# Layer-norm statistics of the steady batches by bn_stats in quarters on VectorE

**Profile.** How to read it: one execution, slowest core, us unless ns; L and a number is a source line. 1 busy time by engine, 2 the same in 40 slices (tenths; PEclk the granted TensorE clock), 3 DMA queues, 4 the chain that set the end, 5 groups by cost and what they waited for, 6 DMA issues and landing times.

```text
span 650.3 us, 9289 instructions
## 1 busy us (share of the span) xinstructions
PE 596.7 (92%) x2926; PEld 377.7 (58%) x2926; DVE 365.5 (56%) x866; ACT 332.7 (51%) x537; POOL 317.6 (49%) x369
## 2 busy tenths in 40 slices
PE   0477889989999999999999999999999999999998
PEld 0354544556666566655666566655666566655566
DVE  5576746884457635674357625674357625477222
ACT  5222334445664565455664465445664565445555
POOL 5775453586526843576526853576614520143011
PEclk9997999999999999999999999999999999999999
DMA  6553455105531345106530345206530235200211
GB/s 86 69 120 98 126 117 117 29 6 141 135 65 16 69 105 147 34 10 140 131 70 14 72 97 145 43 9 136 129 76 10 57 83 141 45 17 17 82 34 49
DMA packets 52721, 50.16 MB, mean 77 GB/s; under 512 B 26114, under 2 KB 37186, under 8 KB 52674
## 3 DMA queue, kind: packets, MB, share of 16 engines
q1 hardware_dynamic: 48578, 45.37, 27.0%
q0 software_dynamic: 4096, 4.20, 7.5%
HBM read 7.47 MB, written 4.19 MB: 18 GB/s over the span
## 4 chain that ended last, share of the span: by engine, by line
PE 82%; DVE 8%; issue 4%; DVEq 2%; ACT 2%; POOL 2%; DMA 0%; ACTq 0%; POOLq 0%
PE Y L727 19%; PE S L708 10%; PE S L709 9%; PE F L824 8%; PE M L782 8%; PE S L782 5%; PE T L753 5%; PE F L829 4%; PE F L802 4%; PE T L758 2%; PE F L810 2%; DVE pm L1024 2%; POOL G L492 1%; DVEq L940 1%; DVE M L1021 1%
## 5 line engine op out<-in xcount | busy, mean ns | idle before, releaser
L626 ACT ACTIVATE prob<-S 128x1024 f32<-128x1024 f32 (+2 forms) x160 | 143.3, 896 | 155.4 <-PE S L709 152.8
L727 PE MATMUL Y<-prob,X 128*64 128x512 f32 (+3 forms) x640 | 159.2, 555 | 0.0
L492 POOL DMA_INDIRECT G<-in_table,rows_all x128 | 126.8, 991 | 32.8 <-issue 24.9
L708 PE MATMUL S<-Q,K 128*128 128x512 f32 (+1 forms) x320 | 129.1, 408 | 11.5 <-DVE pm L1024 4.5
L709 PE MATMUL S<-Q,K 128*128 128x512 f32 (+1 forms) x320 | 116.2, 367 | 0.0
L1024 DVE TENSOR_REDUCE pm<-S 128x1 f32<-128x512 f32 x104 | 70.3, 686 | 42.0 <-PE S L782 41.7
L1024 DVE TENSOR_REDUCE pm<-M 128x1 f32<-128x512 f32 x88 | 60.7, 690 | 57.4 <-PE M L782 57.0
L708 PEld LDWEIGHTS S<-Q,K 128*128 128x128 f32 x320 | 60.6, 189 | 34.6 <-issue 20.4
L782 PEld LDWEIGHTS M<-K,Q 128*128 128x128 f32 x145 | 27.4, 189 | 85.9 <-DVE pm L1024 38.4
L782 PE MATMUL M<-K,Q 128*128 128x512 f32 (+2 forms) x145 | 68.3, 471 | 0.8 <-DVE pm L1024 0.8
L613 ACT ACTIVATE hid<-F,wexp 128x256 f32<-128x256 f32 x112 | 46.9, 470 | 39.7 <-PE F L824 39.5
(11 more groups left out here) (144 smaller groups left out, 832.1 us busy)
## 6 DMA issues: line engine op xcount, KB each, us to landing
K<-QKh SPq DMA_DIRECT2D x64, 128.0 KB, 2.4
Q<-QKh SPq DMA_DIRECT2D x64, 128.0 KB, 2.4
wexp<-experts SPq DMA_DIRECT2D x60, 129.0 KB, 2.1
K<-QKl SPq DMA_DIRECT2D x32, 128.0 KB, 2.4
Q<-QKl SPq DMA_DIRECT2D x32, 128.0 KB, 2.5
H<-G SPq DMA_DIRECT2D x8, 512.0 KB, 3.3
out<-O SPq DMA_DIRECT2D x32, 128.0 KB, 1.9
G<-in_table,rows_all POOLq DMA_INDIRECT x128, 3.7
```

Source lines behind the costliest of these rows:

```text
L492: nc.gpsimd.indirect_dma_start(out=G[nb % 2][:, t, :], out_offset=None, in_=table_rows, in_offset=bass.IndirectOffsetOnAxis(ap=rows_all[:, ...
L626: nc.scalar.activation(prob[s % PBUF][:, first:end], S[s % 2][:, first:end], ACT.Exp).then_inc(p_ready, 1)
L708: nc.tensor.matmul(dst, K1[par][:, ks], Q1[par][:, qs], start=True, stop=False)
L727: ins = nc.tensor.matmul(Y[D * half:D * half + D, q0:q0 + w], X[par][:, part[0], :], prob[s % PBUF][:, col:col + w], start=first and not ( ...
```

**Starting point.**

| | before |
|---|---|
| median of 3 runs | 652.0 us |
| the profiled execution | 652.11 us |
| its span | 650.3 us |
| TensorE matmul busy | 596.7 us (92%) |
| VectorE busy | 365.5 us (56%) |
| ScalarE busy | 332.7 us (51%) |
| GpSimd busy | 317.6 us (49%) |
| chain that ended last | TensorE 82%, VectorE 8%, issue 4%, VectorE queue 2% |

**Task.**

```python
def _layernorm(x, axis=-1, eps=1e-05):
    m = jnp.mean(x, axis=axis, keepdims=True)
    v = jnp.var(x, axis=axis, keepdims=True)
    return (x - m) / jnp.sqrt(v + eps)

h = table[:, 3*64:4*64][ids]                 # 8 x 2048 x 64
h = h + attention(_layernorm(h))             # causal, head size 64, rope on 16 values
h = h + ffn(_layernorm(h))                   # 64 -> 128, 2 layers with expert by token group, -> 64
```

**Change tried.** The mean and the variance of a steady batch's two norms now come from bn_stats and bn_aggr on VectorE, one instruction of each per tile, a quarter of a batch (4 tiles) at a time. For the first norm the quarters stand at steps 17, 18, 19 and 0, for the second at steps 10 and 12 of the batch's own iteration and 1 and 2 of the next. The squares on ScalarE are gone. GpSimd centres and takes the power by halves, and the product of the second norm stands at step 4 instead of 6.

```diff
@@ -358,10 +356,14 @@
 
             return (b, par, s - lag) if s >= lag else (b - 1, 1 - par, s - lag + NS)
 
-        def normalised(b, s, stage):
-
-            nb = b + 1 if stage == "x" else b + 2
-            return nb if 2 <= nb < BATCH and s == {"sum": 17, "square": 18, "var": 19, "x": 2}[stage] else None
+        def in_queue(nb):
+
+            return 2 <= nb < BATCH
+
+        def spread_at(b, s):
+
+            found = [(b + 2, c) for at, c in ((17, 0), (18, 1), (19, 2)) if at == s] + [(b + 1, 3) for at in (0,) if at == s]
+            return [(nb, c) for nb, c in found if in_queue(nb)]
 
         def is_it(b, n):
 
@@ -501,16 +503,13 @@
                 nc.gpsimd.tensor_tensor(st[:, 5, tiles], st[:, 4, tiles], lnc[:, 0:1].broadcast_to([P, TPB]),
                                         ALU.pow).then_inc(first_rstd, 1)
 
-            def centre(n, src):
-
-                nc.gpsimd.tensor_tensor(xn[n][:, :, :], src, stat[n][:, 1, :].unsqueeze(2).broadcast_to([P, TILES, D]),
-                                ALU.subtract).then_inc(ln_xc[n], 1)
-
-            def deviation(n, tiles):
-
-                st = stat[n]
-                return nc.gpsimd.tensor_tensor(st[:, 5, tiles], st[:, 4, tiles],
-                                               lnc[:, 0:1].broadcast_to([P, tiles.stop - tiles.start]), ALU.pow)
+            def centre_half(n, src, h):
+
+                some, wide = slice(TILES // 2 * h, TILES // 2 * h + TILES // 2), [P, TILES // 2, D]
+                nc.gpsimd.tensor_tensor(xn[n][:, some, :], src[:, some, :], mv[n][:, some, 0:1].broadcast_to(wide),
+                                        ALU.subtract)
+                nc.gpsimd.tensor_tensor(stat[n][:, 5, some], stat[n][:, 4, some],
+                                        lnc[:, 0:1].broadcast_to([P, TILES // 2]), ALU.pow).then_inc(ln_rstd[n], 1)
 
             def normalise(n, dst):
 
@@ -546,23 +545,27 @@
                     cut(cb, cs)
                 if b == 0 and s in ROWS_AT:
                     first_deviation(1, ROWS_AT.index(s))
-                nb = normalised(b, s, "x")
-                if nb:
-                    pool.wait_ge(ln_rstd[0], nb - 1)
-                    if due(NS * (nb - 1)):
-                        pool.wait_ge(p_used, NS * (nb - 1))
-                    normalise(0, X[nb % 2][:, :, 0:D - 1])
+                if s == 2 and in_queue(b + 1):
+                    pool.wait_ge(ln_rstd[0], 2 * b)
+                    pool.wait_ge(p_used, NS * b)
+                    normalise(0, X[(b + 1) % 2][:, :, 0:D - 1])
+                for at, nb, h in ((19, b + 2, 0), (0, b + 1, 1)):
+                    if s == at and in_queue(nb):
+                        pool.wait_ge(ln_var[0], 2 * nb - 3 + h)
+                        if nb == 2 and h == 0:
+                            pool.wait_ge(first_x, 2 * BLOCKS)
+                        centre_half(0, G[nb % 2], h)
+                if s == 16 and attends and not is_it(b, 7):
+                    pool.wait_ge(ln_var[1], 2 * b + 1)
+                    if due(b):
+                        pool.wait_ge(ln_l, b)
+                    centre_half(1, H1[par], 0)
                 if s == 3 and before and not is_last(b):
-                    pool.wait_ge(ln_sum[1], b)
-                    centre(1, H1[1 - par][:, :, :])
-                nb = normalised(b, s, "sum")
-                if nb:
-                    pool.wait_ge(ln_sum[0], nb - 1)
-                    centre(0, G[nb % 2][:, :, :])
-                nb = normalised(b, s, "var")
-                if nb:
-                    pool.wait_ge(ln_var[0], nb - 1)
-                    deviation(0, slice(0, TILES)).then_inc(ln_rstd[0], 1)
+                    pool.wait_ge(ln_var[1], 2 * b)
+                    centre_half(1, H1[1 - par], 1)
+                if s == 4 and before and not is_last(b):
+                    pool.wait_ge(ln_rstd[1], 2 * b)
+                    normalise(1, xn[1][:, :, :])
                 for (k, c, nb) in t_events(b, s):
                     if k == "proj" and nb > 0:
                         pool.wait_ge(t_free, t_before("proj", c, nb)[0] + 1)
@@ -574,11 +577,6 @@
                         nc.gpsimd.tensor_tensor(rt[:, 0], r, cos, ALU.mult).then_inc(turned, 1)
                         pool.wait_ge(turned, 4 * (nb - 1) + c + 1)
                         nc.gpsimd.tensor_tensor(r, rt[:, 0], rt[:, 1], ALU.add).then_inc(roped, 1)
-                if s == 6 and before and not is_last(b):
-                    pool.wait_ge(ln_var[1], b)
-                    deviation(1, slice(0, TILES)).then_inc(ln_rstd[1], 1)
-                    pool.wait_ge(ln_rstd[1], b)
-                    normalise(1, xn[1][:, :, :])
                 if s == 1 and looks:
                     pool.wait_ge(hres_in, 16 * (b + 1))
                 if looks and 1 <= s <= TILES:
@@ -662,19 +660,9 @@
                                 ins = relu(h[:, cols], bank[:, cols],
                                            w[:, r, 2 * HID + layer:2 * HID + layer + 1])
                         ins.then_inc(l_free if is_last(b) else f_free, 1)
-                if s == 4 and before and not is_last(b):
-                    act.wait_ge(ln_xc[1], b)
-                    act.wait_ge(ln_x[0], b if prepares else BATCH - 2)
-                    nc.scalar.activation(xn[0][:, :, :], xn[1][:, :, :], ACT.Square).then_inc(ln_sq[1], 1)
                 if s == 8 and before and not is_last(b):
                     act.wait_ge(ln_x[1], b)
                     nc.scalar.activation(X2s[:, :, 0:D], xn[1][:, :, :], ACT.Copy).then_inc(ln_h, 1)
-                nb = normalised(b, s, "square")
-                if nb:
-                    act.wait_ge(ln_xc[0], nb - 1)
-                    if due(nb - 2):
-                        act.wait_ge(ln_l, nb - 2)
-                    nc.scalar.activation(xn[1][:, :, :], xn[0][:, :, :], ACT.Square).then_inc(ln_sq[0], 1)
             run(prologue, step)
 
         @block.tensor
@@ -933,15 +921,19 @@
                     if part == N_EXPERTS // 2:
                         ins.then_inc(ready, 1)
 
-            def sums(n, which, src):
-
-                v, st = nc.vector, stat[n]
-                v.tensor_reduce(st[:, 2 * which, :], src, AX.X, ALU.add)
-                v.drain()
-                if which == 0:
-                    v.tensor_scalar(st[:, 1, :], st[:, 0, :], 1.0 / D, None, ALU.mult).then_inc(ln_sum[n], 1)
-                else:
-                    v.tensor_scalar(st[:, 4, :], st[:, 2, :], 1.0 / D, EPS, ALU.mult, ALU.add).then_inc(ln_var[n], 1)
+            def spread(n, src, c):
+
+                v, tiles = nc.vector, range(TPB * c, TPB * c + TPB)
+                v.drain()
+                for t in tiles:
+                    v.bn_stats(moments[:, t, :], src[:, t, :])
+                v.drain()
+                for t in tiles:
+                    v.bn_aggr(mv[n][:, t, :], moments[:, t, :])
+                if c % 2:
+                    half = slice(TPB * (c - 1), TPB * (c + 1))
+                    v.drain()
+                    v.tensor_scalar(stat[n][:, 4, half], mv[n][:, half, 1], EPS, None, ALU.add).then_inc(ln_var[n], 1)
 
             def low_part():
                 nc.vector.tensor_tensor(X2s[:, :, D:P], xn[1][:, :, :], X2s[:, :, 0:D].bitcast(F32),
@@ -1058,14 +1050,12 @@
                         first_rows(1, ROWS_AT.index(s))
                     if s in NORM_AT:
                         first_norm(1, NORM_AT.index(s))
-                nb = normalised(b, s, "sum")
-                if nb:
-                    dve.wait_ge(*rows_in(nb))
-                    sums(0, 0, G[nb % 2][:, :, :])
-                nb = normalised(b, s, "var")
-                if nb:
-                    dve.wait_ge(ln_sq[0], nb - 1)
-                    sums(0, 1, xn[1][:, :, :])
+                for nb, c in spread_at(b, s):
+                    if c == 0:
+                        dve.wait_ge(*rows_in(nb))
+                        if due(nb - 2):
+                            dve.wait_ge(ln_x[0], nb - 2)
+                    spread(0, G[nb % 2], c)
                 todo = pieces(b, s)
                 half = (len(todo) + 1) // 2
                 for point in range(2):
@@ -1111,12 +1101,12 @@
                 if is_last(b) and s == 2:
                     for part in range(2):
                         last_norm(3, 1 - par, part)
-                if s == 2 and before and not is_last(b):
-                    v.drain()
-                    sums(1, 0, H1[1 - par][:, :, :])
-                if s == 5 and before and not is_last(b):
-                    dve.wait_ge(ln_sq[1], b)
-                    sums(1, 1, xn[0][:, :, :])
+                if s in (1, 2) and before and not is_last(b):
+                    spread(1, H1[1 - par], s + 1)
+                if s in (10, 12) and attends and not is_it(b, 7):
+                    if s == 10 and due(b):
+                        dve.wait_ge(ln_x[1], b)
+                    spread(1, H1[par], s // 2 - 5)
             run(prologue, step)
```

(4 more changed lines are left out.)

**After the run.** Change in run time: +1.6%.

The changed kernel took 662.2 us (median of 4 runs, 659.7 to 665.6) beside 652.2 us before: a ratio of 1.0156, 95% interval 1.011 to 1.0203, so slower by about 10 us. The profiled execution took 659.68 us with a span of 657.0 us, 6.7 us more than the span before. Its four runs lie further apart than those of before, with a granted clock of 0.987 to 0.995.

What follows compares the result with a forecast made beforehand. TensorE was taken to bound the steady stretch, busy 73.93 of 75 us. Late step 2 maxima (+3.5 to +8 us) less step 5's return (1.5 to 3.5 us) made about +2.5 us: 654.5 us, range 648.5 to 661.

Steps and rivals of the forecast that it cites:

- What bounds the kernel: Steady stretch: TensorE bounds it, busy 73.93 of 75 us, so at most about 1.1 us per 75 can be won.
- The squares taken off ScalarE: 13 squares on ScalarE, 1.06 us each, removed; called off the path, as the row maxima don't wait for them.
- The price of the quarters: VectorE: 1.2 us a quarter, 1.5 with epsilon; a norm 5.4 us instead of 2.8, about 34 us more in 13 norms.
- The failed step: A quarter ahead of step 2's score maxima frees banks later; TensorE loses 0.5 to 1.2 us in each of 7 batches.
- GpSimd's half centring only ahead of a mask cut: Step 0: GpSimd's wait, 0.95 us centring and about 1.7 power move the cut from 270.80 to about 273.6, just in time.
- The gain at step 5: A 1.2 us VectorE reduction ahead of step 5's maxima goes: 0.2 to 0.5 us per batch back, 1.5 to 3.5 us.
- the same addition to H as in the forecast: VectorE addition around 273 us in the kernel before: took 2.06 us, against 0.43 for its like at 277.25.

**Why the prediction was wrong.**

It forecast 654.5 us, at most 661, and the kernel took 662.2. The direction was right and its reason mostly not.

- **What bounds the kernel.** TensorE, busy 73.9 of 75 us, so that little could be won: that held. The squares taken off ScalarE (13 us of it) were called off the path, and no gain shows; no run tried them alone.
- **The price of the quarters.** A quarter was put at 1.2 us, 1.5 with epsilon, and a power of 8 columns at 1.7. The trace shows 214 ns for one bn_stats (four back to back take 0.60 us), 157 ns for one bn_aggr (four take 0.38 us) and 1.70 us for the power. VectorE's busy time grew by 26 us, where 34 with the gaps was said.
- **The failed step: where TensorE would lose.** The forecast took a steady iteration of the kernel for all seven. In it, an addition just ahead of step 2's row maxima took 2.06 us and VectorE had no gap, so the new quarter of step 1 was to delay those maxima and cost TensorE 0.5 to 1.2 us in each batch. Less what step 5 gives back, that made +2.5 us, some 0.4 us per batch (the middle of its own terms is +3.3). In the three middle stretches, from iteration 2 to 5, the loss was 0.1 to 0.4 us. The size held there, but by another path, which was luck. There the 2.06 us addition became a 0.43 us one: GpSimd's product of X, which had begun 0.09 us ahead of it, now begins at 280.04 us, when the addition is through at 278.75 us, as GpSimd waits for the fourth quarter of step 0 ahead of its power. The next addition met that product instead and took 1.06 us, where it had taken 0.43. So of a quarter of 1.1 us, 1.0 us was found in what the old order had lost. What the forecast missed lies in the iterations that are not like this one: +2.4 us from iteration 0 to 1, +3.0 from 1 to 2, +0.9 and +1.4 from 5 to 7.
- **What it didn't count, and the main cause of the outcome.** In iteration 1 alone VectorE also has eight additions of the shared expert to the routed ones, 0.7 us each. The new quarter in step 1 pushed one of them against GpSimd's 1.9 us product of X. It then took 2.68 us, the row maximum behind it was late, TensorE waited 2.1 us, and the granted clock of the next 4 us was 0.63. With only that addition and the quarter exchanged, all work kept, the addition took 0.69 us, the wait and the low clock were gone, and the kernel took 657.1 us instead of 662.2. That is 5 of the 10 us (4.2 by the ratios to the old kernel). The late gather, told next, is the second cause: smaller by the medians, about as large by the ratios. With all eight additions left out, it took 653.1 us, beside 649.5 us for the old kernel without them, so 6.8 of the 10 us hang on the additions being there; about 2 us of these lie in the last stretches, as said below, and not in this meeting. The Trainium skill, "SBUF — State Buffer", section "SBUF: two separate sides", says that VectorE and GpSimd share one pair of ports, taken for a whole instruction by whichever starts first, and that a VectorE operation with two SBUF inputs needs it against a GpSimd operation that reads SBUF. The trace agrees that such an addition waits for the product: 2.68 us beside it, 0.69 us ahead of it, and 0.66 us for a reduction of one PSUM input under it. Who is first can't be read from the recorded starts alone: the 2.68 us addition has a start 0.24 us ahead of the product's, while a mask cut of GpSimd, begun at 127.61 us, was still running.
- **The late gather.** The forecast saw GpSimd's half centring only ahead of a mask cut. That cut came just in time, as said (TensorE waited 0.9 us for cuts in the whole span). But the half centring and power of step 16, 2.7 us, also stand ahead of the last row gather. In iteration 0 the first quarter then waited 2.1 us for the rows, the row maximum behind it came late, and TensorE waited 2.7 us. The forecast had put this at nothing. With the gather issued first, the kernel took 658.9 us, 3 us less (4.1 by the ratios); with the additions out as well, 650.1 us, against 653.1 with the additions out alone.
- **The gain at step 5.** The forecast gave 0.2 to 0.5 us per batch. The old reduction of 1.2 us there was gone, and so was the wait of 0.2 us per iteration for the maximum behind it: the lower end.

What stays open is the loss at the end. In the stretch from iteration 6 to 7 the changed kernel lost 1.4 us. There the same addition to H as in the forecast was long again, started 0.02 us after GpSimd's product, and ahead of it VectorE had stood 0.39 us in an idle that no releaser ended:

```profile
499.83 0.42 DVE L1083 TENSOR_TENSOR att<-F,rec 128x256 f32<-128x256 f32 x1 [0.39 <-issue]
500.35 2.14 DVE L1086 TENSOR_TENSOR H<-att,H 128x256 f32<-128x256 f32 x1
...
500.33 1.88 POOL L517 TENSOR_TENSOR X<-xn,stat 128x1008 f32<-128x1008 f32 x1
```

The same idle and the same 2.14 us stand in the kernels with the gather first and with the two operations exchanged, and their stretch took 74.7 us too. Without the eight additions of iteration 1 that idle was absent, the addition began 0.3 us ahead of the product and took 0.60 us, and the stretch took 72.9 us. So some 2 of the 6.8 us are this, and why the idle comes and goes with them is not known. Nor is it known why the clock fell after the wait of 2.1 us and not after that of 2.7 us.

**What to carry to other kernels.**

Where one engine is 98% busy, don't price work on another by its sum or by a typical iteration: look for the iterations that carry something extra (a first one whose gathers run close, one with a preparation in it) and put the new work into their order. Ahead of every VectorE operation with two SBUF inputs ask which GpSimd operation will be running when it is reached: here a 1.1 us quarter in front made it 2 us longer, and exchanging the two won 4 to 5 us with no work saved. A wait of some 2 us on a busy TensorE can cost more than its length, if the granted clock falls behind it, so look at both.

**What the runs showed of the hardware.**

- A VectorE addition of two SBUF operands (128x516) took 0.68 us alone and 2.68 us when a GpSimd product (1.87 us) started 0.24 us after the start that the trace gives it, and a mask cut of GpSimd was running at that start. The same product left bn_aggr (four in 0.38 us) and a reduction from PSUM (0.66 us) as they were.
- Either of the two can be the one that waits, and the recorded starts alone don't say which. An addition to H with a start 0.29 us ahead of GpSimd's product took 0.60 us instead of 0.42, and the product 2.04 us instead of 1.88. Additions with a start 0.24 and 0.57 us ahead took 2.68 and 2.77 us, with the product at 1.87 and 1.91 us. One with a start 0.02 us behind took 2.14 us.
- After a stretch of 4 us with 1.91 us of matmuls the granted clock was 0.63 in the next 4 us; with 3.60 us of matmuls in the same stretch, it stayed at 1.00. Around a wait of 2.8 us, with 1.44 us of matmuls in 4 us, it was 0.78 and 0.80 in that stretch and the next. But two waits of 2.7 us, with 1.97 and 1.29 us of matmuls in 4 us, left it at 1.00. What decides is not shown.
- Longer runs have a lower clock: the changed kernel's four lie 6 us apart, from 659.7 us at 0.995 to 665.6 us at 0.987, those with the two operations exchanged 3 us apart, from 0.992 to 0.997. In which waits the slower ones lost it no trace shows.
